# Two-layer graph attention on 8 cores: first loads split over two issuing engines, layer 2 weights prepared later

## The chip, the cores and the metric

One Trainium2 chip, eight NeuronCores, one batch element of eight on each. The metric is the device time of the slowest core, in microseconds (us). TensorE is PE (PEld is its weight load), VectorE is DVE, ScalarE is ACT, GpSimd is POOL and SyncE is SP.

## The reference

Each batch element has `x` of 1024 rows by 256. Layer 1 is a linear attention under a shared adjacency matrix, layer 2 an eight-head softmax attention with biases. Both add their input and are followed by a layer norm.

```python
def layer_1(x, adjacency, Wq, Wk, Wv):
    q, k, v = x @ Wq.T, x @ Wk.T, x @ Wv.T
    rel = adjacency.T * (q @ k.T)
    rel = rel / norm(rel, axis=2, keepdims=True)
    return rel @ v
def layer_2(x, adj, Wq, bq, Wk, bk, Wv, bv, Wo, bo):      # 8 heads of 32
    q, k, v = [(x @ W + b) in heads for W, b in ...]
    scores = q @ k.T / sqrt(32) + (1 - adj) * -1e9
    return softmax(scores) @ v @ Wo + bo
x = layernorm(x + layer_1(...)); x = layernorm(x + layer_2(...))
```

## The kernel before

Everything is written by hand: each engine has one instruction stream (`block.sync`, `block.gpsimd`, `block.tensor`, `block.scalar`, `block.vector`), and semaphores order them. Nothing is scheduled by a planner. The host passes `x` and its transpose. The 1024 rows are 8 tiles (`T`) of 128; `HALF` is 512 columns, and half `h` stands for 4 tiles.

To keep precision, a matrix product is made in three passes over a high part (a copy rounded by ACT) and a low part (the difference, by DVE). So most operands pass ACT (`high_...`) and then DVE (`low_...`) before PE takes them.

The order of PE's work in layer 1:

- **Setup** (L552): the product of Wq and Wk into `A0`, from `w0`, 8 matmul records.
- **`values0(0)`** (L544, `wv0T,xT`): the values of tiles 0 to 3, as two jobs "v0". They need Wv (`wv0_in`, then ACT L841 and DVE L978) and the first two pairs of `xT` (`xT_in[0]`, `xT_in[1]`, then ACT L837 and DVE L973).
- **`project_g(0)`** (L564), **`values0(1)`** (L544) with pairs 2 and 3 of `xT`, then **`rel_tiles(0)`** (L544, `G,xT`, 48 matmuls), whose first one starts what is called here the rel stage.
- During the rel stage DVE multiplies each tile by the mask (`rf`, L1020, waiting for `adj_in`) and makes the low part (`rel`, L1012), ACT makes the high part and the square (L867, L871), and POOL adds the squares (L440). The sum gives the norm (`norm_columns`, L603).
- **The first output stage**, `out_tiles(0)`, 4 tiles of 24 matmuls. DVE adds each to `xs` (L1042) and takes statistics (L1046); POOL then makes `rstd` (L413, L415). Meanwhile ACT turns half of the mask into negatives (L877).
- The same for half 1, with `turn_x1(0)` and the projections of layer 2 (`project_qk`, L642) in between. These need `w1`, the split weights of layer 2 (`w1_high`, `w1_low`).

Layer 2's attention follows, from about 93 us to the end; the change does not touch it.

The weights of layer 2 arrive in `w1in`. In the kernel before it lies in the space of `pt`. DVE scales its query part by `QSCALE` (L994), ACT rounds the three parts (L859), and DVE makes the low parts (L999). All of this stands between `project_g(0)` and the rel stage. SP issues all of the loads, in the order of its code. POOL clears `QS` and `KS0` (L429) at the start; `QS` is first filled by a DMA in layer 2, behind `stacks_ready`.

Of the kernel before, what the change touches and what calls it, by code (L numbers as in the profile page):

```python
# [24 lines left out]
ALU = mybir.AluOpType  # L25
ACT = mybir.ActivationFunctionType
F32 = mybir.dt.float32
# [104 lines left out]
def build(nc, x, xt, adj, wq0, wk0, wv0, wq1, bq1, wk1, bk1, wv1, bv1, wo1, bo1, out):  # L132
    with ExitStack() as ctx:
        def sb(name, shape, dt=F32):
            return ctx.enter_context(nc.sbuf_tensor(name, shape, dt))
# [40 lines left out]
        qhi = QO = sb("QO", [P, HG, N])  # L176
        qlo = sb("qlo", [P, HG, N])
        k0 = sb("k0", [P, 2, N])
        QS = sb("QS", [P, 2, HPG, GQ])
        KS0 = sb("KS0", [P, HPG, N])  # L180


# [45 lines left out]
        rT = k0[:, 1, 0:GQ]  # L228


        w0, w1in = [pt[:, 0, k, 0:6].rearrange("p (w c) d -> p w c d", c=C) for k in range(2)]


        passed = sem("passed")
# [93 lines left out]
        def alone(eng, signal, value):  # L328

            eng.wait_ge(signal, value)  # L330
            eng.sem_inc(passed, 1)

        def load_k(sp, hg, cols, inc):

            for j in range(HPG):
                for r in range(HPG if hg else PARTS):
                    sp.dma_start((KS1 if hg else KS0)[r * HD:(r + 1) * HD, j, cols],
                                 (k1 if hg else k0)[j * HD:(j + 1) * HD, r % 2, cols]).then_inc(ks_in[hg][j], inc)
# [17 lines left out]
        @block.sync  # L356
        def _(sp):

            for c in range(C):
                for w, src in enumerate((wq0, wk0)):  # L360
                    sp.dma_start(w0[:, w, c], wview(src)[:, c]).then_inc(w0_in[c], 16)
            sp.dma_start(w0[:, 2], wview(wv0)).then_inc(wv0_in, 16)
            for p in range(PAIRS):
                cols = slice(2 * p * P, 2 * (p + 1) * P)
                sp.dma_start(xTin[:, :, cols], xTv[:, :, cols]).then_inc(xT_in[p], 16)
            for w, src in enumerate((wq1, wk1, wv1)):
                sp.dma_start(w1in[:, w], wview(src)).then_inc(w1_in, 16)
            for dst, src in ((bqc, bq1), (bkc, bk1)):
                for c in range(C):
                    sp.dma_start(dst[:, c:c + 1], src[c * P:(c + 1) * P].rearrange("(p a) -> p a", a=1)) \  # L370
                      .then_inc(w1_in, 16)

            for h in range(2):
                cols = slice(h * HALF, (h + 1) * HALF)
                for k in range(ADJ):
                    tiles = slice(k * T // ADJ, (k + 1) * T // ADJ)
                    sp.dma_start(negmask[:, tiles, cols], adjv[:, tiles, cols]).then_inc(adj_in[h][k], 16)
                if h == 0:
                    sp.dma_start(xs[:], xv).then_inc(x_in, 16)
            sp.dma_start(wo[:], wview(wo1)).then_inc(wo_in, 16)  # L380
            for dst, src in ((bvb, bv1), (bob, bo1)):
                sp.dma_start(dst[:], row(src).to_broadcast([P, D])).then_inc(wo_in, 16)
            first, second = slice(0, HALF), slice(HALF, N)

            sp.wait_ge(drained, 1 + done(("qk", 0, 0)))
            sp.wait_ge(stacks_ready, 2)
            load_k(sp, 0, first, 16)
            sp.wait_ge(drained, 1 + done(("qk", 0, 1)))
            load_first_q(sp)

            sp.wait_ge(drained, 1 + done(("qk", 1, 0)))
            load_k(sp, 0, second, 16)

            sp.wait_ge(drained, 1 + done(("qk", 1, 2)))
            load_k(sp, 1, slice(0, N), 32)

            for g in range(2, GROUPS):


                sp.wait_ge(scores, 1 + (g - 1) * UPG)  # L400
                load_q(sp, g)


            for n, (first, end) in enumerate(OUT_TILES):
                sp.wait_ge(*((y_pool, POOL_TILES[first]) if first in POOL_TILES else (y_ready, OUR_TILES[n])))
                sp.dma_start(ov[:, first:end], x1[:, first:end]).then_inc(out_done, 16)
            sp.wait_ge(out_done, 16 * len(OUT_TILES))
# [10 lines left out]
        def _(pool):  # L418
# [6 lines left out]
                               pattern=[[-1, P]], channel_multiplier=1).then_inc(consts, 1)  # L425


            for stack in (QS, KS0):
                pool.memset(stack[:], 0.0).then_inc(stacks_ready, 1)  # L429

            def add_squares(h):

# [10 lines left out]
            for h in range(2):  # L443
                tiles = slice(h * TH, (h + 1) * TH)

                add_squares(h)

                pool.wait_ge(nsq_ready, h + 1)
                pool.tensor_tensor(rnorm[:, tiles], nsq[:, tiles], mhalf[:, tiles], ALU.pow) \
                    .then_inc(rnorm_ready, 1)  # L450


                for k, part in enumerate((tiles,) if h == 0 else (slice(TH, T - 1), slice(T - 1, T))):
                    inverse_deviation(pool, h + k, part).then_inc(rstd_ready, 1)
                if h == 0:

                    alone(pool, rstd_ready, 1)
                    for t in range(2):
                        pool.tensor_scalar(x1[:, t], x1[:, t], mv[:, t, 0:1], rstd[:, t:t + 1],
                                           ALU.subtract, ALU.mult).then_inc(x1_ready, 1)  # L460
# [358 lines left out]
        def _(act):  # L819
# [17 lines left out]
                    act.activation(xT[:, 0, c, cols], xTin[:, c, cols], ACT.Copy).then_inc(xT_high, 1)  # L837


            act.wait_ge(wv0_in, 16)  # L840
            act.activation(wv0T[:, 0], w0[:, 2], ACT.Copy).then_inc(wv0_high, 1)  # L841
            high_xT(0)
# [5 lines left out]
            def high_v0(h):  # L848
                for p in range(h * T // 4, (h + 1) * T // 4):
                    high_half(v0h[:, 2 * p:2 * p + 2, :].rearrange("p t d -> p (t d)"), ("v0", p))  # L850
# [2 lines left out]
            for m in range(C):  # L853
                high_half(G[:, 0, m, :], ("G", 0, m))

            act.wait_ge(w1_in, 16 * (3 + 2 * C))
            act.wait_ge(q_scaled, 2)
            for w in range(3):
                act.activation(w1[:, w, 0], w1in[:, w], ACT.Copy).then_inc(w1_high, 1)  # L859
            high_v0(1)  # L860

            def rel_high(h, tiles):

# [9 lines left out]
            def negate_mask(h):  # L873

                cols = slice(h * HALF, (h + 1) * HALF)
                act.wait_ge(drained, 1 + done(("rel", h, T - 1)))
                act.activation(negmask[:, :, cols], negmask[:, :, cols], ACT.Identity,  # L877
                               bias=maskc[:], scale=-MASK).then_inc(mask_ready, 1)
# [14 lines left out]
            for m in range(C):  # L893
                high_half(G[:, 0, m, :], ("G", 1, m))
            negate_mask(0)
            rel_high(1, range(TURN_AT))
            high_x1T(0)
            rel_high(1, range(TURN_AT, T))
# [54 lines left out]
        def _(dve):  # L953
# [31 lines left out]
            def low_v0(h):  # L985
                for p in range(h * T // 4, (h + 1) * T // 4):
                    pair = [w[:, 2 * p:2 * p + 2, :].rearrange("p t d -> p (t d)") for w in v0]
                    low_half(pair[1], pair[0], ("v0", p))

            low_v0(0)  # L990

            dve.wait_ge(w1_in, 16 * (3 + 2 * C))
            for what in (w1in[:, 0], bqc[:]):
                v.tensor_scalar(what, what, QSCALE, None, ALU.mult).then_inc(q_scaled, 1)  # L994
            for m in range(C):
                low_half(G[:, 1, m, :], G[:, 0, m, :], ("G", 0, m))
            for w in range(3):
                dve.wait_ge(w1_high, w + 1)
                v.tensor_tensor(w1[:, w, 1], w1in[:, w], w1[:, w, 0].bitcast(F32), ALU.subtract) \  # L999
                    .then_inc(w1_low, 1)  # L1000
            low_v0(1)

            def low_x1T(h):
                for c in range(C):
# [26 lines left out]
            def norm_out(h):  # L1031

                dve.wait_ge(cols_ready, h + 1)
                v.tensor_copy(nsq[:, h * TH:(h + 1) * TH], PS[:, COLS, 0:TH]).then_inc(nsq_ready, 1)

            def residual(h):

                dve.wait_ge(rnorm_ready, h + 1)
                dve.wait_ge(x_in, 16)
                for i in range(TH):  # L1040
                    t = h * TH + i
                    v.scalar_tensor_tensor(out=x1[:, t], in0=fill_wait(("out", h, i))[:, 0:D],  # L1042
                                           scalar=rnorm[:, t:t + 1], in1=xs[:, t], op0=ALU.mult,
                                           op1=ALU.add).then_inc(drained, 1)
                    dve.wait_ge(drained, 1 + done(("out", h, i)))
                    v.bn_stats(stats[:, t], x1[:, t]).then_inc(stat_step, 1)  # L1046

                    if i == TH - 1 or (h == 1 and i == TH - 2):
                        alone(dve, stat_step, t + 1)
                        for n in range(h * TH, t + 1) if h == 0 or i < TH - 1 else (t,):  # L1050
                            last = v.bn_aggr(mv[:, n], stats[:, n])
                        last.then_inc(var_ready, 1)
# [32 lines left out]
            for m in range(C):  # L1085
                low_half(G[:, 1, m, :], G[:, 0, m, :], ("G", 1, m))
            norm_out(0)
            residual(0)
            mask_rel(1)
            cut(0, (0, 1))  # L1090
# [154 lines left out]
```

## Time and profile before

| | |
|---|---|
| Median of 3 runs | 243.64 us (243.37 to 243.73) |
| Span of the profiled execution, core 7, the slowest | 241.7 us |
| Spans of the eight cores | 237.9 to 241.7 us |
| PE, DVE, ACT, POOL busy, share of the span | 93%, 76%, 66%, 31% |
| PE waits for loads, core 7 | 4.1 us for the weights of the setup |
| PE waits for DVE ahead of `values0(0)`, core 7 | 2.7 us |

The span is from a core's first instruction to its last. The profiled execution's own device time is not listed apart from its spans; its slowest span is 1.94 us shorter than the median of the runs. PE's busy share says little by itself, since its matmuls take longer at the lower clock and count as busy then too.

### The profile page before, as it was taken

Reading aid. Unit: us, or ns where it says so; the run is one execution under the profiler, and the core shown is the slowest. Engines: PE = TensorE matmul, PEld = TensorE weight load, DVE = VectorE, ACT = ScalarE, POOL = GpSimd, SP = SyncE. Lnnn points to the kernel's source line nnn. Section 1 sums busy time; section 2 is a strip of 40 time slices with the busy share of each in tenths; the row PEclk is TensorE's granted clock in tenths of the full one; section 3 lists DMA queues with packets and bytes.
Section 4 is the critical chain, followed back from the end, with each engine's and each line's share of the span. In section 5 each row is a group of like instructions: output and inputs, shape, how many; then the busy total and the mean of one; then the engine's idle time right before and its main releaser. Section 6 shows DMA issues by size and latency. Waiting matters only on the chain.

```text
span 241.7 us, 4717 instructions; the slowest of 8 cores (237.9 to 241.7 us)
## 1 busy us (share of the span) xinstructions
PE 224.8 (93%) x1774; PEld 166.6 (69%) x1774; DVE 184.2 (76%) x322; ACT 159.8 (66%) x277; POOL 74.4 (31%) x91
## 2 busy tenths in 40 slices
PE   3599999998799999889999999999999999999991
PEld 1499889986599897566666666666666666657771
DVE  0457996379954757999789789788898878996864
ACT  2536777045590225999888888989889877876710
POOL 9100496057360740006031031050220310461262
PEclk9999999999999999999999999999999999999997
DMA  6999920000014424961010010020110100001012
GB/s 129 277 295 312 308 71 3 3 0 0 0 35 102 106 51 104 214 151 51 1 48 20 5 48 15 14 56 3 33 33 4 43 24 0 0 3 46 0 46 87
DMA packets 14501, 16.55 MB, mean 68 GB/s; under 512 B 2960, under 2 KB 11152, under 8 KB 14480
## 3 DMA queue, kind: packets, MB, share of 16 engines
q1 hardware_dynamic: 14480, 16.26, 24.8%
q8 instruction: 14, 0.23, 0.4%
q14 instruction: 7, 0.06, 0.1%
HBM read 8.39 MB, written 1.05 MB: 39 GB/s over the span
## 4 chain that ended last, share of the span: by engine, by line
PE 74%; DVE 9%; POOL 5%; ACT 4%; DMA 3%; issue 2%; SPq 1%; POOLq 0%; DVEq 0%
PE PS L704 25%; PE PS L544 17%; PE PS L718 13%; PE PS L692 11%; POOL QO L440 5%; DMA xTin<-in_xT 3%; PE PS L642 3%; DVE nr L1111 2%; PE PS L738 2%; DVE rel L1012 2%; ACT nr L909 1%; PE PS L564 1%; DVE rf L1020 1%; PE PS L603 1%; DVE w L999 1%
## 5 line engine op out<-in xcount | busy, mean ns | idle before, releaser
L1111 DVE CUSTOM_DVE_ANT_0 nr<-PS,negmask 128x1024 f32<-128x1024 f32 x64 | 77.8, 1217 | 6.6 <-PE PS L692 5.0
L909 ACT ACTIVATE nr<-nr,least 128x1024 f32<-128x1024 f32 x64 | 73.4, 1147 | 2.8 <-DVE least L1111 2.6
L704 PEld LDWEIGHTS PS<-ident,nr 128*128 128x128 f32 x512 | 54.8, 141 | 28.2 <-issue 24.3
L704 PE MATMUL PS<-ident,nr 128*128 128x128 f32 x512 | 70.1, 279 | 2.0 <-ACT pt L939 1.3
L939 ACT ACTIVATE pt<-PS 128x512 f32<-128x512 f32 x64 | 38.0, 594 | 16.5 <-PE PS L704 15.8
L1196 DVE COPY pt<-PS 128x512 f32<-128x512 f32 x56 | 38.6, 689 | 8.9 <-PE PS L704 8.3
L692 PE MATMUL PS<-KS,QS 128*128 128x512 f32 x128 | 45.1, 433 | 0.0
L478 POOL TENSOR_TENSOR rrow<-rowsum,minus 128x8 f32<-128x8 f32 (+1 forms) x8 | 12.5, 1562 | 89.6 <-ACT nr L909 89.6
L718 PE MATMUL PS<-pt,vs 128*32 128x256 f32 x448 | 35.2, 390 | 0.0
L867 ACT ACTIVATE rel<-rf 128x512 fp32r<-128x512 f32 x16 | 10.1, 631 | 20.9 <-DVE rf L1020 20.9
L544 PE MATMUL PS<-v0h,rel 128*128 128x256 f32 x128 | 23.8, 284 | 0.0
L544 PE MATMUL PS<-G,xT 128*128 128x512 f32 x96 | 22.4, 391 | 0.0
L718 PEld LDWEIGHTS PS<-pt,vs 128*32 128x32 f32 x448 | 9.1, 108 | 18.4 <-issue 15.7
L544 PEld LDWEIGHTS PS<-v0h,rel 128*128 128x128 f32 x128 | 20.2, 192 | 0.1
L544 PEld LDWEIGHTS PS<-G,xT 128*128 128x128 f32 x96 | 17.8, 188 | 3.6
L692 PEld LDWEIGHTS PS<-KS,QS 128*128 128x128 f32 x128 | 19.5, 191 | 0.3
L440 POOL TENSOR_TENSOR QO<-QO,sq 128x512 f32<-128x512 f32 x12 | 17.6, 1463 | 6.4 <-ACT sq L871 5.3
L1012 DVE TENSOR_TENSOR rel<-rf,rel 128x512 fp32r<-128x512 f32 x16 | 17.9, 1131 | 0.5 <-ACT rel L867 0.4
L544 PE MATMUL PS<-v0l,rel 128*128 128x256 f32 x64 | 18.1, 283 | 0.0
L544 PEld LDWEIGHTS PS<-v0l,rel 128*128 128x128 f32 x64 | 12.3, 192 | 0.1
L909 ACT ACTIVATION_READ_ACCUMULATOR nr<-nr,least 128x1 f32 x64 | 12.3, 193 | 0.0
L1042 DVE SCALAR_TENSOR_TENSOR x<-PS,rnorm,xs 128x256 f32<-128x256 f32 x8 | 3.9, 484 | 11.0 <-PE PS L544 8.7
(101 smaller groups left out, 260.9 us busy)
## 6 DMA issues: line engine op xcount, KB each, us to landing
negmask<-in_adj SPq DMA_DIRECT2D x4, 1024.0 KB, 13.0
KS<-k SPq DMA_DIRECT2D x16, 128.0 KB
KS<-k SPq DMA_DIRECT2D x24, 64.0 KB, 2.0
QS<-QO SPq DMA_DIRECT2D x48, 32.0 KB, 1.9
xTin<-in_xT SPq DMA_DIRECT2D x4, 256.0 KB, 6.8
xs<-in_x SPq DMA_DIRECT2D x1, 1024.0 KB, 14.2
QS<-qlo SPq DMA_DIRECT2D x24, 32.0 KB, 1.9
out<-x SPq DMA_DIRECT2D x3, 256.0 KB, 2.2
```

The source lines that it names most:

```text
L440: pool.tensor_tensor(sums, sq[:, (i - 1) % SQ] if m == 1 else sums, sq[:, i % SQ], ALU.add) \
L478: pool.tensor_tensor(rrow[:, cols], rowsum[:, units], minus[:, cols], ALU.pow).then_inc(rrow_ready, 1)
L544: last = mm(to, stationary(r), moving(k), start=first and n == 0, stop=final and n == 2)
L692: last = mm(PS[:, 2 * (u % 2) + h], QS[:, g % 2, j, qi * P:(qi + 1) * P].bitcast(F32R), (KS1 if hg else KS0)[:, j, h * HALF:(h + 1) * HALF ...
L704: last = nc.tensor.transpose(PS[:, 4 + k, i * P:(i + 1) * P], nr[:, u % NRING, t * P:(t + 1) * P], ident[:])
L718: last = mm(PS[j * HD:(j + 1) * HD, SUMS, 0:GQ], vs[:, t, h * HD:(h + 1) * HD], pt[:, g % 2, j, t, :], start=(t == 0), stop=(t == T - 1))
L867: act.activation(rel[:, 0, m, :], rf[:, i % RF], ACT.Copy).then_inc(high, 1)
L909: act.activation(nr[:, u % NRING], nr[:, u % NRING], ACT.Exp, bias=least[:, u:u + 1], scale=-1.0, accum_out=rowsum[:, u:u + 1]).then_inc(p ...
L939: act.activation(pt[:, g % 2, j, 0:TH, qi * P:(qi + 1) * P], PS[:, 4].rearrange("p (t q) -> p t q", q=P), ACT.Copy).then_inc(pt_a, 1)
L1012: v.tensor_tensor(rel[:, 1, m, :], rf[:, i % RF], rel[:, 0, m, :].bitcast(F32), ALU.subtract).then_inc(rel_cut, 1)
L1111: v.tensor_tensor_reduce(out=nr[:, u % NRING], in0=PS[:, k:k + 2].rearrange("p k n -> p (k n)"), in1=negmask[:, q0 // P + qi], scale=1.0, ...
L1196: v.tensor_copy(pt[:, g % 2, j, TH:T, qi * P:(qi + 1) * P], PS[:, 5].rearrange("p (t q) -> p t q", q=P)).then_inc(pt_b, 1)
```

## The change

Three things are moved. (1) ACT issues the load of Wv and of pairs 0 and 1 of `xT`, ahead of its first computation; SP keeps the setup weights and pairs 2 and 3. (2) SP issues the loads of the layer 2 weights and biases behind the first half of the mask and `xs`. They go to a new `w1in`, which shares its space with `QS`; so `QS` is cleared by POOL after the last of the three low parts has been made. (3) The scaling and the split of these weights go from ahead of the rel stage to the first output stage: ACT's part behind `negate_mask(0)`, DVE's scaling behind `norm_out(0)`, and its three low parts one by one behind the statistics of output tiles 0 to 2.

```diff
-        QS = sb("QS", [P, 2, HPG, GQ])
+        QS, w1in = overlay(2 * HPG * GQ, [("QS", [P, 2, HPG, GQ], F32)], [("w1in", [P, 3, C, D], F32)])
...
+        def load_xT(eng, p):
+            cols = slice(2 * p * P, 2 * (p + 1) * P)
+            eng.dma_start(xTin[:, :, cols], xTv[:, :, cols]).then_inc(xT_in[p], 16)
+        def load_w1(sp):
+            for w, src in enumerate((wq1, wk1, wv1)):
+                sp.dma_start(w1in[:, w], wview(src)).then_inc(w1_in, 16)
...
-            sp.dma_start(w0[:, 2], wview(wv0)).then_inc(wv0_in, 16)
-            for p in range(PAIRS):
-                cols = slice(2 * p * P, 2 * (p + 1) * P)
-                sp.dma_start(xTin[:, :, cols], xTv[:, :, cols]).then_inc(xT_in[p], 16)
-            for w, src in enumerate((wq1, wk1, wv1)):
-                sp.dma_start(w1in[:, w], wview(src)).then_inc(w1_in, 16)
...
+            for p in range(PAIRS // 2, PAIRS):
+                load_xT(sp, p)
...
                     sp.dma_start(xs[:], xv).then_inc(x_in, 16)
+                    load_w1(sp)
...
-            for stack in (QS, KS0):
-                pool.memset(stack[:], 0.0).then_inc(stacks_ready, 1)
+            pool.memset(KS0[:], 0.0).then_inc(stacks_ready, 1)
...
+                if h == 0:
+                    pool.wait_ge(w1_low, 3)
+                    pool.memset(QS[:], 0.0).then_inc(stacks_ready, 1)
...
+            act.dma_start(w0[:, 2], wview(wv0)).then_inc(wv0_in, 16)
+            for p in range(PAIRS // 2):
+                load_xT(act, p)
             act.wait_ge(wv0_in, 16)
...
             negate_mask(0)
+            high_w1()
             rel_high(1, range(TURN_AT))
...
                     v.bn_stats(stats[:, t], x1[:, t]).then_inc(stat_step, 1)
+                    if h == 0 and i < TH - 1:
+                        low_w1(i)
...
             norm_out(0)
+            scale_q()
             residual(0)
```

SP's queue after the four loads of the setup weights; `pt` stands for the places of `w0` and `w1in` in its space. Before:

```order
L362 DMA pt<-in_L_gnn_Wv 128x2x256
L365 DMA xTin<-in_xT 128x2x256 x4
L367 DMA pt<-in_L_gnn_Wq 128x2x256
L367 DMA pt<-in_L_gnn_Wk 128x2x256
L367 DMA pt<-in_L_gnn_Wv 128x2x256
L370 DMA bqc<-in_L_gnn_bq 128x1 x2
L370 DMA bkc<-in_L_gnn_bk 128x1 x2
L377 DMA negmask<-in_adj 128x4x512 x2
L379 DMA xs<-in_x 128x8x256
```

SP's queue from the same place, after the change:

```order
L336 DMA xTin<-in_xT 128x2x256 x2
L383 DMA negmask<-in_adj 128x4x512 x2
L385 DMA xs<-in_x 128x8x256
L341 DMA w1in<-in_L_gnn_Wq 128x2x256
L341 DMA w1in<-in_L_gnn_Wk 128x2x256
L341 DMA w1in<-in_L_gnn_Wv 128x2x256
L344 DMA bqc<-in_L_gnn_bq 128x1 x2
L344 DMA bkc<-in_L_gnn_bk 128x1 x2
L383 DMA negmask<-in_adj 128x4x512 x2
```

Three loads have left SP's queue, and the seven loads for layer 2 stand behind the mask's first half and `xs`. The start of ACT's stream, before:

```order
L841 ACT_TABLE_LOAD
L841 ACTIVATE wv0T<-pt 128x512 [waits wv0_in]
L837 ACTIVATE xT<-xTin 128x256 [waits xT_in0]
L837 ACTIVATE xT<-xTin 128x256
L837 ACTIVATE xT<-xTin 128x256 [waits xT_in1]
```

ACT's start after the change:

```order
L850 DMA pt<-in_L_gnn_Wv 128x2x256
L336 DMA xTin<-in_xT 128x2x256 x2
L854 ACT_TABLE_LOAD
L854 ACTIVATE wv0T<-pt 128x512 [waits wv0_in]
L847 ACTIVATE xT<-xTin 128x256 [waits xT_in0]
```

The three loads come first, without a wait, and the table load comes behind them. DVE's stream in the first output stage, before, from the norm's columns to the third tile:

```order
L1034 COPY nsq<-PS 128x4 [waits cols_ready]
L1042 SCALAR_TENSOR_TENSOR x<-PS,rnorm,xs 128x256 [waits bank_filled,x_in,rnorm_ready]
L1046 BN_STATS stats<-x 128x6 [waits drained]
L1042 SCALAR_TENSOR_TENSOR x<-PS,rnorm,xs 128x256 [waits bank_filled]
L1046 BN_STATS stats<-x 128x6 [waits drained]
L1042 SCALAR_TENSOR_TENSOR x<-PS,rnorm,xs 128x256 [waits bank_filled]
```

The same stretch of DVE after the change:

```order
L1056 COPY nsq<-PS 128x4 [waits cols_ready]
L1017 TENSOR_SCALAR w1in<-w1in 128x512 [waits w1_in]
L1017 TENSOR_SCALAR bqc<-bqc 128x2
L1064 SCALAR_TENSOR_TENSOR x<-PS,rnorm,xs 128x256 [waits bank_filled,x_in,rnorm_ready]
L1068 BN_STATS stats<-x 128x6 [waits drained]
L1022 TENSOR_TENSOR w<-w1in,w 128x512 [waits w1_high]
L1064 SCALAR_TENSOR_TENSOR x<-PS,rnorm,xs 128x256 [waits bank_filled]
L1068 BN_STATS stats<-x 128x6 [waits drained]
L1022 TENSOR_TENSOR w<-w1in,w 128x512 [waits w1_high]
```

The two scalings now stand ahead of the first output tile, and one low part behind each tile's statistics.

## Rows read from the trace of the kernel before

**Rows 1.** Spans and mean granted clock of single cores

```profile
core 2: 237.9 us, clock 0.999
...
core 4: 239.9 us, clock 0.998
...
core 7: 241.7 us, clock 0.994
```

**Rows 2.** Chain that ended last, core 7: start, us on the chain, what

```profile
3.05 6.44 DMA xTin<-in_xT
...
21.15 1.80 DVE w L999 x3
...
29.04 1.58 POOL QO L440
```

**Rows 3.** Timeline, core 7: start us, us, instruction, [idle before <-releaser]

```profile
0.86 1.28 ACT L841 ACT_TABLE_LOAD   x1 [0.86 <-PEq L1234]
...
3.05 2.00 SPq L365 DMA_DIRECT2D xTin<-in_xT  x4
...
6.11 2.07 PE L552 MATMUL PS<-pt 128*128 128x256 f32 x4 [0.26 <-DMA pt<-in_L_gnn_Wk]
...
9.52 1.49 ACT L837 ACTIVATE xT<-xTin 128x256 fp32r<-128x256 f32 x4 [1.24 <-DMA xTin<-in_xT]
...
10.87 5.46 PE L544 MATMUL PS<-wv0T,xT 128*128 128x256 f32 x24 [2.69 <-DVE xT L973]
...
22.07 11.07 PE L544 MATMUL PS<-G,xT 128*128 128x512 f32 x48
```

**Rows 4.** Timeline of PE, core 2

```profile
9.48 3.04 PE L544 MATMUL PS<-wv0T,xT 128*128 128x256 f32 x24 [1.08 <-DVE xT L973]
...
17.97 2.22 PE L544 MATMUL PS<-G,xT 128*128 128x512 f32 x9
```

**Rows 5.** Timeline of PE, core 4

```profile
10.13 4.73 PE L544 MATMUL PS<-wv0T,xT 128*128 128x256 f32 x24 [1.99 <-DVE xT L973]
...
20.30 0.40 PE L544 MATMUL PS<-G,xT 128*128 128x512 f32 x1
```

**Rows 6.** Stretches, core 7: us, DVE busy, PEclk, DMA share, GB/s

```profile
4.00:5.00 1.00, 0.00 (x0) 1.00 0.41 141
...
9.00:10.00 1.00, 0.03 (x1) 1.00 1.06 372
```

**Rows 7.** Loads of `xTin`, issue to landing: core 0, then core 7

```profile
DMA to landing us min/median/max: 4.1/5.6/7.9
...
DMA to landing us min/median/max: 6.4/6.8/7.2
```

**Rows 8.** Line L544, core 7, 9 to 14.5 us: ns min/median/max

```profile
L544 PE MATMUL PS<-wv0T,xT x17: 415/415/550, 10.9 to 14.4; 128*128 128x256 f32 x17
```

**Rows 9.** Stretch, core 3: us, busy PE, PEld, DVE, ACT, POOL, PEclk, DMA

```profile
11.00:12.00 1.00, 1.00 (x6) 1.00 (x6) 0.97 (x3) 1.00 (x4) 0.00 (x0) 0.50 1.10 353
```

**Rows 10.** Timeline, core 7: work that moves, and its old and new cover

```profile
1.41 1.80 POOL L429 MEMSET QS<- 128x2048 f32 x1
...
17.61 0.42 DVE L994 TENSOR_SCALAR pt<-pt 128x512 f32<-128x512 f32 x1
...
20.21 1.68 ACT L859 ACTIVATE w<-pt 128x512 fp32r<-128x512 f32 x3
...
25.08 0.69 DVE L1020 TENSOR_TENSOR rf<-PS,negmask 128x512 f32<-128x512 f32 x1 [0.33 <-PE PS L544]
...
41.59 0.48 DVE L1042 SCALAR_TENSOR_TENSOR x<-PS,rnorm,xs 128x256 f32<-128x256 f32 x1 [1.15 <-POOL rnorm L449]
...
43.26 0.48 DVE L1042 SCALAR_TENSOR_TENSOR x<-PS,rnorm,xs 128x256 f32<-128x256 f32 x1 [0.73 <-PE PS L544]
```

**Rows 11.** Timeline, core 7: the end of the first output stage

```profile
46.66 0.43 DVE L1046 BATCH_NORM_STATS2 stats<-x 128x6 f32<-128x256 f32 x1
...
50.57 0.20 POOL L413 TENSOR_TENSOR rstd<-mv,eps 128x4 f32<-128x4 f32 x1 [9.02 <-DVE mv L1051]
...
51.23 0.63 ACT L867 ACTIVATE rel<-rf 128x512 fp32r<-128x512 f32 x1 [10.30 <-DVE rf L1020]
```

More of the change, by code:

```diff
@@ L228, in build @@
         rT = k0[:, 1, 0:GQ]
-        w0, w1in = [pt[:, 0, k, 0:6].rearrange("p (w c) d -> p w c d", c=C) for k in range(2)]
+        w0 = pt[:, 0, 0, 0:6].rearrange("p (w c) d -> p w c d", c=C)
         passed = sem("passed")
@@ L331, in alone @@
             eng.sem_inc(passed, 1)
+        def load_xT(eng, p):
[4 more added lines that the diff above has]
+                sp.dma_start(w1in[:, w], wview(src)).then_inc(w1_in, 16)
+            for dst, src in ((bqc, bq1), (bkc, bk1)):
+                for c in range(C):
+                    sp.dma_start(dst[:, c:c + 1], src[c * P:(c + 1) * P].rearrange("(p a) -> p a", a=1)) \
+                      .then_inc(w1_in, 16)
         def load_k(sp, hg, cols, inc):
@@ L361, in _ @@
                     sp.dma_start(w0[:, w, c], wview(src)[:, c]).then_inc(w0_in[c], 16)
-            sp.dma_start(w0[:, 2], wview(wv0)).then_inc(wv0_in, 16)
-            for p in range(PAIRS):
-                cols = slice(2 * p * P, 2 * (p + 1) * P)
-                sp.dma_start(xTin[:, :, cols], xTv[:, :, cols]).then_inc(xT_in[p], 16)
-            for w, src in enumerate((wq1, wk1, wv1)):
-                sp.dma_start(w1in[:, w], wview(src)).then_inc(w1_in, 16)
[L368 to L371, printed above, removed]
+            for p in range(PAIRS // 2, PAIRS):
+                load_xT(sp, p)
             for h in range(2):
@@ L854, in _, with high_w1 @@
                 high_half(G[:, 0, m, :], ("G", 0, m))
[L856 to L859, printed above, removed]
             high_v0(1)
+            def high_w1():
+                act.wait_ge(w1_in, 16 * (3 + 2 * C))
+                act.wait_ge(q_scaled, 2)
+                for w in range(3):
+                    act.activation(w1[:, w, 0], w1in[:, w], ACT.Copy).then_inc(w1_high, 1)
             def rel_high(h, tiles):
@@ L990, in _, with scale_q, low_w1 @@
             low_v0(0)
-            dve.wait_ge(w1_in, 16 * (3 + 2 * C))
-            for what in (w1in[:, 0], bqc[:]):
-                v.tensor_scalar(what, what, QSCALE, None, ALU.mult).then_inc(q_scaled, 1)
             for m in range(C):
                 low_half(G[:, 1, m, :], G[:, 0, m, :], ("G", 0, m))
-            for w in range(3):
+            low_v0(1)
+            def scale_q():
+                dve.wait_ge(w1_in, 16 * (3 + 2 * C))
+                for what in (w1in[:, 0], bqc[:]):
+                    v.tensor_scalar(what, what, QSCALE, None, ALU.mult).then_inc(q_scaled, 1)
+            def low_w1(w):
                 dve.wait_ge(w1_high, w + 1)
@@ L1000, in _ @@
                     .then_inc(w1_low, 1)
-            low_v0(1)
             def low_x1T(h):
```

## The prediction, made before the change was run

> **What bounds the kernel now.** I read the cores first, since the metric is the slowest one. Core 7 ends at 241.7 us, core 4 at 239.9, core 2 at 237.9 [rows 1]. Then I compared where PE begins the rel stage: 22.07 us on core 7 [rows 3], 20.30 on core 4 [rows 5], 17.97 on core 2 [rows 4]. From there to the end it is 219.6, 219.6 and 219.9 us. So the cores differ only in their first 22 us, and every us that the slowest core gains before the rel stage should reach the end, as long as nothing later starts to wait.
>
> The chain of core 7 tells what those 22 us are made of: it begins with 6.44 us for the first part of `xTin` [rows 2]. In the timeline PE finishes the setup at 6.11 + 2.07 = 8.18 us and then sits idle 2.69 us, until 10.87 [rows 3]. It waits for ACT and DVE, which waited for `xTin`: landed 9.5, ACT's copy at 9.52, PE 1.35 us behind it [rows 3].
>
> The second part is PE's clock. The first values take 5.46 us on core 7 for 24 matmuls, 4.73 on core 4, 3.04 on core 2 [rows 3 to 5]. The granted clock is shown as 0.50, that is 1.2 GHz, on core 3 with 6 matmuls begun in a us [rows 9]. Core 7 has 415 ns for one matmul [rows 8], so I take it that it ran at 1.2 GHz as well, though its clock is listed as 1.00 [rows 6]. From the first value matmul to the rel stage it takes 17.97 - 9.48 = 8.5 us on core 2, 10.2 on core 4, 11.2 on core 7. The late start and the low clock are two separate losses of the slow core.
>
> **(1) The loads issued by ACT.** ACT starts its table load at 0.86 us and then waits for Wv [rows 3]. Three issues before it cost 3 x 0.50 us (2.00 us for 4 issues on SP [rows 3]), so the table is loaded by about 3.7 us; ACT's first input comes much later, and this costs nothing. If the landing came so early that the cover was gone, it would cost at most those 1.5 us. The first part of `xTin` is issued at about 0.86 + 0.50 = 1.36 instead of 3.05 us, 1.7 us earlier.
>
> What it is worth depends on the DMA engines. Lower bound of the gain: the engines are the limit, and nothing lands earlier. Upper bound: the fastest load of this kind took 4.1 us [rows 7], which would land it at 5.5 us; then the setup's end (8.18) and not the landing holds PE, and the gain is 2.69. The share from 4 to 5 us is only 0.41 at 141 GB/s, where later stretches reach 372 [rows 6]. So there is room in the very time into which the load moves. I take the same 6.4 us from issue to landing as core 7 has now [rows 7]: landed at 7.8, PE at 7.8 + 1.35 = 9.15.
>
> The setup weights must not become later than that. They now share the engines with ACT's loads. Their last one landed at about 6.1, and the four matmuls behind it took 2.07 [rows 3]. A delay of up to 0.9 us fits into 9.15. I take **1.7 us** gained on core 7 (10.87 to 9.15).
>
> The Trainium skill ("DMA: Bandwidth & Descriptors", section "Issuing engines are not separate DMA queues") says that loads issued by several engines interleave on the same 16 DMA engines, and that only the issue time is saved. By that rule there is nothing in the move beyond the earlier issue; it speaks against any gain from a second queue as such, and it is the first rival below.
>
> **(2) The clock.** Now PE idles 2.69 us between setup and values. With values at 9.15 the gap is at most 1.0 us, less if the setup weights slip. Core 2, with 1.08 us idle, ran its values in 3.04 us [rows 4]. Core 4, with 1.99, did not [rows 5]. So the slowest core should get to the full clock earlier, counted from its first value matmul. But it is the worst of eight cores that counts, and I do not give all eight the 8.5 us of core 2. I take core 4's 10.2 in place of core 7's 11.2: **1.0 us**. Bounds: 0 (11.2 as now) and 2.7 (8.5).
>
> **(3) The split of the layer 2 weights leaves the time ahead of the rel stage.** DVE loses 0.42 us of scaling and 1.80 us of low parts, ACT 1.68 us [rows 2, 10]. The chain lists the low parts, so it looks like 1.8 us of gain. But the mask multiplication of tile 1 begins at 25.08, after DVE idled 0.33 us for PE [rows 10], and POOL's chain of additions, 1.58 us each [rows 2], can only start after tile 1 is squared. Tile 0 would begin about 0.5 us earlier, tile 1 would not. I take **0**. Upper bound: 0.3 where DVE's lateness passed through; lower bound 0.
>
> The weights themselves need no place in the queue ahead of the mask any more. The mask's first half, now issued ahead of them, lands earlier, where nobody waits for it.
>
> **(4) The same work in the first output stage.** DVE's scaling (0.42 and a small one) falls into the 1.15 us in which it waits for `rnorm` [rows 10]. ACT can round after its mask half and has 10.30 us idle there [rows 11]: 1.68 us, covered. The low parts are 0.6 us each. Behind tile 0's statistics, DVE is free from about 42.5 to 43.26, and idles 0.73 us there [rows 10]; this one just fits. If it does not, tile 1's residual is some 0.1 us late, and no PE bank is needed so soon. The next two have nearly 2 us each, between a tile's statistics at 46.66 + 0.43 and the next tile near 49. The weights must be there at 40.4: they now stand behind about 3 MB of mask and `xs`, but at the rates of rows 6 that is some 10 us of transfer after about 10 us, so 20 us in hand. Cost 0.
>
> POOL clears `QS` in 1.80 us [rows 10] after the third low part, about 47.1 + 0.7 = 47.8 us, so until 49.6; its next work is `rstd` at 50.57, for which it waits 9.02 us [rows 11]. 0.9 us of margin, cost 0. If the cover were gone, `rstd` and then PE's transposes of `x1` would be late by the excess, 1.8 us at most. At the start POOL's clearing becomes 1.8 us shorter, where it bounds nothing.
>
> **Sum.** On the profiled execution: rel stage at 9.15 + 10.2 = 19.35 instead of 22.07, that is 2.7 us less, span 239.0. The median of the runs is 1.94 us above this span, which I keep: **240.9 us**.
>
> **The rivals.**
>
> *Only the issue time is saved.* 1.7 us earlier, and the slowest core has the same bad clock as now: 243.64 - 1.7 = 241.9. For it: the worst of eight cores is counted, and the runs are close together (243.37 to 243.73), as if the worst always comes. It is also what the page cited above says of the loads. Against it: the gap on PE shrinks.
>
> *The clock comes with it.* All cores behave as core 2 does from the values on: 9.15 + 8.5 = 17.65, a rel stage 4.4 us earlier, 239.2. For it: setup and values become nearly one stretch of work. Against: it must hold on eight cores.
>
> *The loads are hidden by each other.* The engines' share is about 1 from 5 us on, and with two queues the setup weights and `xTin` each get half; `xTin` lands where it did. 243.6. For it: bytes ahead of the first `xTin` are about the same, 1 MB. Against: the 0.41 of rows 6.
>
> *The setup becomes the bound, and it is slower.* ACT's loads delay the last setup weight. Values begin 2.07 us behind it, so from a landing at 8.8 instead of 6.1 the change loses. At 9.4 the rel stage is 0.6 us later: 244.2. For it: these weights now wait for turns against ACT's three loads of 256 KB. Against: only half of 1.5 MB is in front, and a delay of 2.7 us is more than the whole of ACT's loads at 372 GB/s (2.1 us).
>
> **How the numbers follow.** The runs can tell 0.2% (0.5 us) from no change. Chances: my forecast 0.38, issue time only 0.27, clock with it 0.17, hidden 0.11, slower by the setup 0.07. Faster: the first three and a little of the fourth, 0.83. Same 0.09, slower 0.08. The range takes in the second rival (239.2) and reaches past the first towards no change: 239.0 to 243.2.
>
> **What would show it.** The rel stage of the slowest core near 19.4 us, and the end 219.6 us behind it. The first `xTin` landed near 7.8; PE's idle time ahead of the values below 1.1 us; the last setup weight below 7.1. The values' 24 matmuls in less than 5 us on the slowest core. In the output stage no new idle time of PE, the clearing of `QS` over before `rstd`. I am wrong if `xTin` still lands after 9, if the setup's second half starts after 8, or if some wait of PE between 40 and 65 us grows.

## The result

| | before | changed |
|---|---|---|
| Median of 6 runs, us | 243.52 (243.37 to 243.73) | 244.29 |
| Ratio of the times, 95% interval | | 1.003 (1.0018 to 1.0043) |
| Profiled execution: device time, slowest span, us | span 241.7 | 243.97, span 241.8 |
| Spans of the eight cores, us | 237.9 to 241.7 | 237.9 to 241.8 |

The changed kernel is 0.3% slower. The forecast was 240.9 us, 1.1% faster. One of the six runs of the changed kernel (258.82 us) had one die at a lower clock (two cores at 0.88); such runs are left out of every ratio, here and below, but not of the medians, and the other five here are 243.97 to 244.47. The profiled execution is the fastest of these five, so the loss of 0.3% is hardly in its spans (241.8 against 241.7 us); what it shows is where the forecast gain went.

The spans of all cores, with their mean granted clock, show a pattern that is weaker in the kernel before (there the pairs are 0.2, 2.5, 0.8 and 2.2 us apart):

```profile
core 0: 241.8 us, clock 0.998
core 1: 239.4 us, clock 0.992
core 2: 241.2 us, clock 0.997
core 3: 237.9 us, clock 0.995
core 4: 238.3 us, clock 0.996
core 5: 241.8 us, clock 0.996
core 6: 240.9 us, clock 0.996
core 7: 238.6 us, clock 0.997
```

In each pair of neighbours (0 and 1, 2 and 3, ...) one core is 2.3 to 3.5 us behind the other. The late ones are 0, 2, 5 and 6.

PE's timeline on core 0, one of the two slowest, answers to the rows of core 7 before [rows 3]:

```profile
5.28 2.05 PE L562 MATMUL PS<-pt 128*128 128x256 f32 x4 [5.28 <-DMA pt<-in_L_gnn_Wk]
10.30 2.08 PE L562 MATMUL PS<-pt 128*128 128x256 f32 x4 [2.98 <-DMA pt<-in_L_gnn_Wk]
11.82 4.88 PE L554 MATMUL PS<-wv0T,xT 128*128 128x256 f32 x24
16.54 2.96 PE L574 MATMUL PS<-xT,A 128*128 128x512 f32 x12
19.34 2.96 PE L554 MATMUL PS<-wv0T,xT 128*128 128x256 f32 x24
22.14 4.04 PE L554 MATMUL PS<-G,xT 128*128 128x512 f32 x17
```

The second half of the setup starts at 10.30 us instead of 6.11. The values start right behind it, at 11.82 instead of 10.87 (the ends of matmuls are modelled, so the rows overlap), and the rel stage at 22.14 instead of 22.07. The chain of waits, which began with `xTin` before [rows 2], begins with the last setup weight:

```profile
2.11 8.14 DMA pt<-in_L_gnn_Wk
...
10.30 2.08 PE PS L562 x4
12.38 4.32 PE PS L554 x24
```

On the pair's other core, core 1, the setup is one piece and the rel stage starts 3.9 us earlier:

```profile
5.56 4.13 PE L562 MATMUL PS<-pt 128*128 128x256 f32 x8 [5.56 <-DMA pt<-in_L_gnn_Wk]
9.13 3.69 PE L554 MATMUL PS<-wv0T,xT 128*128 128x256 f32 x24
...
18.26 2.00 PE L554 MATMUL PS<-G,xT 128*128 128x512 f32 x8
```

ACT on core 0 did what was forecast at first: it issued early, and Wv was there at 4.42 us. Then it waited 5.03 us for the first `xT` pair (ACTq are ACT's issues of DMAs):

```profile
0.86 0.42 ACTq L850 DMA_DIRECT2D pt<-in_L_gnn_Wv  x1
1.30 1.01 ACTq L336 DMA_DIRECT2D xTin<-in_xT  x2
2.35 1.28 ACT L854 ACT_TABLE_LOAD   x1 [2.35 <-issue]
4.42 0.63 ACT L854 ACTIVATE wv0T<-pt 128x512 fp32r<-128x512 f32 x1 [0.78 <-DMA pt<-in_L_gnn_Wv]
10.07 0.72 ACT L847 ACTIVATE xT<-xTin 128x256 fp32r<-128x256 f32 x2 [5.03 <-DMA xTin<-in_xT]
```

So on core 0 both the setup weights and the first pair came at 10 us. On the early cores 1, 3, 4 and 7 the pair did come early: ACT began with it at 6.17 to 6.43 us. On all eight cores the values no longer wait for `xT` but follow the setup, whose second half starts at 7.34 to 7.62 us on these four and at 10.10 to 11.30 on the others. So the four early cores begin their values at 8.86 to 9.14 us, near the 9.15 of the forecast; but the slowest core counts, and the late ones begin at 11.62 to 12.81. The DMA rows of core 0 (us; DVE busy, PEclk, DMA share, GB/s) answer to [rows 6]:

```profile
4.00:5.00 1.00, 0.00 (x0) 1.00 0.63 82
...
6.00:7.00 1.00, 0.00 (x0) 1.00 1.03 160
```

and the same two of core 1:

```profile
4.00:5.00 1.00, 0.00 (x0) 1.00 0.95 269
...
6.00:7.00 1.00, 0.12 (x1) 1.00 0.99 291
```

The room that I saw in the 0.41 at 141 GB/s of before was none. A hole like it is there, at 82 GB/s, with two queues full. Over 4 to 8 us the late cores 0, 2, 5 and 6 moved 136 to 165 GB/s and the early ones 243 to 265.

The trace also tells which queue was served. Core 0 from 4 to 6 us, with ACT's queue (q10, 0.79 MB in all, its three loads) above SP's (q1): packets, MB, share of the engines' time.

```profile
q10 hardware_dynamic: 211, 0.21, 66.2%
q1 hardware_dynamic: 68, 0.06, 13.1%
```

While the last setup weights, which are in SP's queue, were on their way, three packets of four were ACT's.

### The profile page after: what moved, and what is told of

Same layout as the page of the kernel before. It is cut to its first block, busy times and chain, and to the rows that moved or that the text cites. A ratio compares the mean times of both kernels' runs of the same rounds, so it can differ in the third digit from the quotient of the medians.

```text
span 241.8 us, 4717 instructions; the slowest of 8 cores (237.9 to 241.8 us)
## 1 busy us (share of the span) xinstructions
PE 222.3 (92%) x1774; PEld 164.7 (68%) x1774; DVE 184.4 (76%) x322; ACT 160.3 (66%) x277; POOL 74.6 (31%) x91
## 3 DMA queue, kind: packets, MB, share of 16 engines
HBM read 8.39 MB, written 1.05 MB: 39 GB/s over the span
## 4 chain that ended last, share of the span: by engine, by line
PE 77%; DVE 7%; POOL 5%; DMA 4%; ACT 3%; issue 2%; SPq 1%; POOLq 0%; DVEq 0%
PE PS L714 25%; PE PS L554 19%; PE PS L728 13%; PE PS L702 11%; POOL QO L446 5%; DMA pt<-in_L_gnn_Wk 4%; PE PS L652 3%; DVE nr L1136 2%; PE PS L748 2%; DVE rel L1034 2%; ACT nr L926 1%; PE PS L574 1%; DVE rf L1042 1%; PE PS L562 1%; PE PS L613 1%
## 5 line engine op out<-in xcount | busy, mean ns | idle before, releaser
L562 PE MATMUL PS<-pt 128*128 128x256 f32 x8 | 4.1, 670 | 9.3 <-DMA pt<-in_L_gnn_Wk 9.3
```

## The experiments

Each comparison is with the kernel before, run on the same chip in turn. The main quantity read from each trace is the start of the second half of the setup on the latest core. The last setup weight had landed by then; where PE waited for it, the start is its landing. It is 6.76 us in the kernel before (core 6, where PE did not wait; 6.11 on core 7 is the latest behind a wait) and 11.30 in the changed kernel (core 5, behind a wait). The theories A to E are named in the expectations.

### The loads back on SP

```diff
-            for p in range(PAIRS // 2, PAIRS):
+            sp.dma_start(w0[:, 2], wview(wv0)).then_inc(wv0_in, 16)
+            for p in range(PAIRS):
                 load_xT(sp, p)
...
-            act.dma_start(w0[:, 2], wview(wv0)).then_inc(wv0_in, 16)
-            for p in range(PAIRS // 2):
-                load_xT(act, p)
```

> The changed kernel with the three loads given back to SP, in the order of the kernel before; the later weights and the later split stay. Theory A (ACT's queue takes turns with the setup weights and makes their last part late): the last setup weight lands near 6 us again, PE starts the values by 11, and the time is that of the kernel before or up to 0.5 us less, 243.0 to 243.6. Theory B (the mask, which now follows at once, takes the bandwidth from the first loads): still slow, 244 or more, with the loads of xTin landing later than before.

Measured: 243.84 us, ratio 0.9983 (0.996 to 1.0007). The latest second half starts at 6.95 us (core 7, no wait; the latest behind a wait is 6.72 on core 6). With the queue given back, the weights are early again and the loss is gone, although the mask still follows at once, as theory A has it; the 243.0 to 243.6 expected with it was missed by 0.2 us. The later loads and the later split of the layer 2 weights are, by themselves, worth nothing that can be told.

### ACT's loads as the only edit

```diff
-            sp.dma_start(w0[:, 2], wview(wv0)).then_inc(wv0_in, 16)
-            for p in range(PAIRS):
+            for p in range(PAIRS // 2, PAIRS):
...
+            act.dma_start(w0[:, 2], wview(wv0)).then_inc(wv0_in, 16)
+            for p in range(PAIRS // 2):
+                load_xT(act, p)
             act.wait_ge(wv0_in, 16)
```

> The kernel before with the three loads on ACT's queue as the only edit; the layer 2 weights stay ahead of the mask. Theory A: as slow as the changed kernel, 244.0 to 244.6, the last setup weight at 8 to 10 us on the slowest cores, and pairs of cores (0 with 1, 2 with 3, ...) apart by 2 to 4 us. Theory B: no slower than before, since no mask packets follow at once, 242.5 to 243.6.

Measured: 244.36 us, ratio 1.0006 (0.9973 to 1.004), so the time against the kernel before decides nothing. Against the run with the loads back on SP, made on the same chip, it is longer: the runs that count in the ratios average 244.44 us here and 243.78 there, a difference of 0.7 us with an uncertainty of 0.6. The trace is plainer: the latest second half starts at 10.24 us (core 4), and one core of each pair is 2.0 to 3.5 us behind the other. PE on core 3, the slowest:

```profile
5.08 2.05 PE L555 MATMUL PS<-pt 128*128 128x256 f32 x4 [5.08 <-DMA pt<-in_L_gnn_Wk]
10.03 2.08 PE L555 MATMUL PS<-pt 128*128 128x256 f32 x4 [2.90 <-DMA pt<-in_L_gnn_Wk]
11.54 5.24 PE L547 MATMUL PS<-wv0T,xT 128*128 128x256 f32 x24
```

### The mask behind the layer 2 weights

```diff
             for p in range(PAIRS // 2, PAIRS):
                 load_xT(sp, p)
+            load_w1(sp)
...
-                    load_w1(sp)
```

> The changed kernel with the seven loads for layer 2 ahead of the mask again; ACT's loads and the late split stay. Theory A: as the changed kernel, 244.0 to 244.5, since what competes with the setup weights stays. Theory B: 0.7 us or more faster than the changed kernel, 243.6 or less. It also shows what the late split alone is worth, against the run with ACT's loads as the only edit: by my sum nothing, less than 0.3 us.

Measured: 244.57 us, ratio 1.0002 (0.9975 to 1.003); the latest second half starts at 12.62 us, in an execution of 245.52 us, the longest of those in the ratio. What follows in SP's queue is not the cause; theory B is out. The run differs from the one before it by the late split alone, and the two times are the same within what the runs can tell.

### One load on ACT instead of three

```diff
+            sp.dma_start(w0[:, 2], wview(wv0)).then_inc(wv0_in, 16)
-            for p in range(PAIRS // 2, PAIRS):
+            for p in range(1, PAIRS):
                 load_xT(sp, p)
...
-            act.dma_start(w0[:, 2], wview(wv0)).then_inc(wv0_in, 16)
-            for p in range(PAIRS // 2):
-                load_xT(act, p)
+            load_xT(act, 0)
```

> The changed kernel with only the first xT pair on ACT's queue; Wv and the second pair are back on SP. Theory A: the delay of the last setup weight goes with the bytes on the other queue. 256 KB instead of 768 KB: it lands at 7 to 8.3 us on the slowest core, between 6.8 (none on ACT) and 10 to 12 (three), and the time is 243.6 to 244.1. Theory C (a second queue as such is served badly): as late as with three loads.

Measured: 244.08 us, ratio 0.9998 (0.9971 to 1.0026). The latest second half starts at 7.93 us. With none, one and three loads on the other queue it is 6.8 to 6.95, 7.93, and 10.2 to 12.6 us: the delay grows with what is put there. The time itself does not resolve this step.

### ACT waits for the setup weights

```diff
+            act.wait_ge(w0_in[1], 32)
             act.dma_start(w0[:, 2], wview(wv0)).then_inc(wv0_in, 16)
```

> The changed kernel, where ACT waits for the last setup weight before it issues its three loads. Theory A: nothing takes turns with the setup weights but SP's xT pairs 2 and 3 and the mask, which stand behind them in the same queue: they land by 6.8 us. But ACT's loads then begin at 6 to 7 us against 2.5 MB on SP's queue; the first xT pair lands at 10 to 13 us, and the time is 244.5 or more. Theory C: the setup weights land late here too.

Measured: 252.31 us, ratio 1.0363 (1.0328 to 1.0399). The latest second half starts at 6.87 us, so a second queue does no harm to the weights once it holds nothing beside them. The price is paid by ACT's own loads, beside SP's mask: Wv took 9.7 us to land and the `xTin` pairs 12.1 (core 7):

```profile
5.83 2.07 PE L562 MATMUL PS<-pt 128*128 128x256 f32 x4 [0.35 <-DMA pt<-in_L_gnn_Wk]
19.70 2.69 PE L554 MATMUL PS<-wv0T,xT 128*128 128x256 f32 x11 [11.79 <-DVE xT L991]
```

### Both queues in the order of need

```diff
             for c in range(C):
-                for w, src in enumerate((wq0, wk0)):
-                    sp.dma_start(w0[:, w, c], wview(src)[:, c]).then_inc(w0_in[c], 16)
+                sp.dma_start(w0[:, 0, c], wview(wq0)[:, c]).then_inc(w0_in[c], 16)
+            sp.dma_start(w0[:, 2], wview(wv0)).then_inc(wv0_in, 16)
+            for p in (1, 3):
+                load_xT(sp, p)
...
+            for c in range(C):
+                act.dma_start(w0[:, 1, c], wview(wk0)[:, c]).then_inc(w0_in[c], 16)
+            for p in (0, 2):
+                load_xT(act, p)
```

> The changed kernel with both queues filled in the order of need: SP issues Wq's two parts, Wv, xT pairs 1 and 3, ACT issues Wk's two parts and xT pairs 0 and 2. Theory A: what mattered is what stands ahead of the setup weights; they land by 6 us, earlier than before since two queues issue them, PE starts the values at 8 to 10 us on the slowest core, and the time is 240.5 to 243.0. Theory B: no change against the changed kernel, 244. A third theory (C: two queues at once are served worse than one, whatever they hold): 244 or more, with low GB/s between 3 and 7 us.

Measured: 244.32 us, ratio 1.0008 (0.9982 to 1.0035). The setup weights were early (latest 6.17 us), as theory A said, but the 240.5 to 243.0 that it gave was a miss. On the slowest core the values start at 11.40 us, later than before, and wait for `xTin`:

```profile
6.12 2.08 PE L562 MATMUL PS<-pt 128*128 128x256 f32 x4 [0.40 <-DMA pt<-in_L_gnn_Wk]
11.40 5.46 PE L554 MATMUL PS<-wv0T,xT 128*128 128x256 f32 x24 [3.21 <-DVE xT L991]
```

Issuing from two engines has not brought the whole of the first megabyte any earlier. What can be chosen is what comes first.

### Rows of 2 KB

```diff
-            cols = slice(2 * p * P, 2 * (p + 1) * P)
+            cols = slice(2 * p * P, 2 * (p + 2) * P)
...
-            for p in range(PAIRS):
+            for p in range(0, PAIRS, 2):
                 load_xT(sp, p)
...
-                act.wait_ge(xT_in[p], 16)
+                act.wait_ge(xT_in[p - p % 2], 16)
```

This is the run with all loads on SP, with `xT` in two loads.

> The run with all loads on SP, but xT comes in two loads of 512 columns instead of four of 256, so that a packet is 2 KB instead of 1 KB. Theory A as to bandwidth in bytes: the first half lands when its second pair did before, values start up to 1 us later on fast cores, 243.6 to 244.3. Theory E (the rate is one of packets, not of bytes): both halves land earlier, values start at or before 10 us on the slowest core, 242.5 to 243.4.

Measured: 245.04 us, ratio 1.004 (1.0018 to 1.0062), the values at 12.23 us on the slowest core. It was slower than the 243.6 to 244.3 of theory A too. Fewer and longer packets did not land 512 KB as fast as 256 KB; theory E is out.

### Values first

If only the order can be chosen, what stands ahead of the values? Wq and Wk, half a megabyte, because PE does the setup first. The first values need neither. The run with all loads on SP is edited here:

```diff
+            sp.dma_start(w0[:, 2], wview(wv0)).then_inc(wv0_in, 16)
+            load_xT(sp, 0)
             for c in range(C):
                 for w, src in enumerate((wq0, wk0)):
                     sp.dma_start(w0[:, w, c], wview(src)[:, c]).then_inc(w0_in[c], 16)
-            sp.dma_start(w0[:, 2], wview(wv0)).then_inc(wv0_in, 16)
-            for p in range(PAIRS):
+            for p in range(1, PAIRS):
                 load_xT(sp, p)
...
-            values0(0)
+            values0((0,))
+            setup()
+            values0((1,))
             pe.wait_ge(setup_low, 1)
             project_g(0)
-            values0(1)
+            values0((2, 3))
```

> The run with all loads on SP, with two more edits: SP issues Wv and the first xT pair ahead of the setup weights, and PE does the values of tiles 0 and 1 ahead of the setup and those of tiles 2 and 3 behind it. Theory A (the first loads together are short of bandwidth, and only their order can be chosen): 0.5 MB instead of 1 MB stands ahead of the first values; they start at 7 to 8.5 us, PE then works without a gap over 1 us, and the rel stage of the slowest core starts 0.5 to 1.5 us earlier than before: 242.3 to 243.3. Theory D (PE's total work up to the rel stage, at the low clock, sets the end, so that its idle start now costs what the gap cost before): within 0.3 us of before.

Measured: **242.52 us, ratio 0.995 (0.9929 to 0.9972)**, inside what theory A gave; the first values came at 6.0 to 7.2 us, a little earlier than it said. PE on core 7, the slowest:

```profile
6.90 2.90 PE L556 MATMUL PS<-wv0T,xT 128*128 128x256 f32 x12 [6.90 <-DVE xT L993]
9.59 2.52 PE L565 MATMUL PS<-pt 128*128 128x256 f32 x8
11.76 1.76 PE L556 MATMUL PS<-wv0T,xT 128*128 128x256 f32 x12
13.53 3.06 PE L577 MATMUL PS<-xT,A 128*128 128x512 f32 x12
...
19.23 3.16 PE L556 MATMUL PS<-G,xT 128*128 128x512 f32 x13
```

PE starts 3.1 us later than on core 7 before, but has no gap after that. The granted clock's first recorded rise to full is at 10.86 us, inside the setup, and at 16.87 on core 7 before. The setup's 8 matmuls take 2.52 us; where they run in one piece before, on five cores, they take 3.75. The latest rel stage starts at 20.36 us (core 0), 1.7 us earlier than before. Not all of it reaches the end here, as the last section shows.

### The same with the early split

The edit is the one above, made in the kernel before; the layer 2 weights stay ahead of the mask and are split ahead of the rel stage.

> The kernel before with the values first (both the order of the loads and PE's order) as the only edit; the layer 2 weights are loaded and split where they were. If the late split is worth nothing, as my sum says, the time is that of the run with the values first, 242.2 to 242.9. If the earlier rel stage now meets DVE's 2.4 us of scaling and low parts, or the weights that have not landed, it is 0.5 to 2 us slower than that, with PE idle ahead of the rel stage.

Measured: 242.86 us, ratio 0.9946 (0.9922 to 0.997). The same as with the late split: moving the split was worth nothing here too.

### The same with one load on ACT

```diff
-            load_xT(sp, 0)
...
+            load_xT(act, 0)
             act.wait_ge(wv0_in, 16)
```

> The run with the values first, with the first xT pair issued by ACT as the only further edit, so that Wv and this pair, which the first values need together, are issued at once. Theory A (only what is needed first may take turns): the pair lands at 5 to 5.5 us, as with one queue or 0.4 us earlier, since bandwidth and not the issue limits it; within 0.4 us of the run with the values first, 242.1 to 242.9. If the issue time counts, 0.5 us faster than it, on all cores.

Measured: 243.4 us, ratio 0.9977 (0.9954 to 1.0): both of my numbers for it were missed, it is about 0.3% worse than with one queue (0.9946 in the run above, on the same chip). `xTin`'s first pair is used later, not earlier: ACT begins with it at 4.59 to 5.79 us on the eight cores in the run with one queue, and at 5.19 to 6.65 here. The slowest core of each, 7 there and 2 here:

```profile
5.54 0.72 ACT L853 ACTIVATE xT<-xTin 128x256 fp32r<-128x256 f32 x2 [0.20 <-DMA xTin<-in_xT]
```

```profile
6.45 0.72 ACT L852 ACTIVATE xT<-xTin 128x256 fp32r<-128x256 f32 x2 [2.01 <-DMA xTin<-in_xT]
```

Alone in its queue, the load takes turns with all that SP has issued, the setup weights too. Second in SP's queue, it is ahead of them. Wv, still first in SP's queue, suffers as well: ACT begins with it at 5.15 to 5.91 us on cores 0, 3, 4 and 7, and nowhere later than 4.71 with one queue.

### The change with PE's order alone

The edit is the part in PE of the values first, made in the changed kernel.

> The changed kernel, loads and all, with only PE's order changed: values of tiles 0 and 1, then the setup, then the values of tiles 2 and 3. Theory A: the late setup weights no longer hold back the values, but on the slowest cores the first xT pair lands at 9 to 10 us too, since it takes turns with them. The rel stage of the slowest core starts at 20.5 to 22 us, the time is 243.0 to 244.1, 0.2 to 1 us faster than the changed kernel, and slower than the run with the values first on one queue by 0.7 us or more. If PE's order were all that counts, it would reach that run's 242.5.

Measured: 245.83 us, ratio 1.0075 (1.0049 to 1.0101), slower than the changed kernel; I expected it to be a little faster, with the latest rel stage at 20.5 to 22 us, and it starts at 24.66. On core 4, the slowest, the first pair was there only at 10.40 us, and now PE does nothing until the values can start:

```profile
11.75 2.90 PE L554 MATMUL PS<-wv0T,xT 128*128 128x256 f32 x12 [11.75 <-DVE xT L994]
```

PE's order does not pay without the queue's order. The queue's order without PE's was not tried.

## Why the prediction was wrong, step by step

**What bounds the kernel: right.** From the rel stage to the end it is 219.6 to 219.7 us on seven of the eight cores of the changed kernel (219.6 to 220.2 before), and the two slowest cores are the two with the latest rel stage.

**(1) The loads on ACT: wrong, and this is the step that failed.** The term that failed is the setup weights' delay: I let it fit into 0.9 us of slack, and put the first values at 9.15 us behind an earlier `xTin`. On the four early cores that came out (8.86 to 9.14). On the late ones it did not: the last setup weight came 4.2 us later than on core 7 before (10.30 against 6.11 us), and 4.5 us latest against latest, so that the values started at 11.8 to 12.8 us on the two slowest cores, bound by the setup and not by `xTin`. The undo run gives 6.95 us again, the run with this edit alone 10.24, one load instead of three 7.93. I had the mechanism as the last rival and gave it 7%. What I did wrong was its price: I divided ACT's bytes by the 372 GB/s of a later stretch, 2.1 us for all of them, and took a single low row, 0.41 at 141 GB/s, for free room. Over 4 to 8 us core 7 before moved 185 GB/s, and core 0 of the changed kernel 165. If all of ACT's 768 KB go ahead of the last setup weight, these rates give 4.3 to 4.8 us, an estimate beside the 4.2 measured. The values also followed 1.5 us behind the start of the second half and not the 2.07 of the rival, so the change loses only from a landing at about 9.4 us, and the landing was later than that. Turn-taking is not the whole account: by 10.30 us SP's queue on core 0 had moved 1.14 MB, twice the setup weights, so a part of them was held up while later loads of the same queue passed; why is open. The whole row of stretches on the slowest core should have been read, not one low row and one high one.

The landing of the first pair was wrong too on the late cores: about 10 us instead of 7.8 on core 0 and 9.1 on core 5. On core 0 it took over 8 us from its issue, and not the 6.4 that I carried over.

**(2) The clock: near in size, on another ground.** I forecast 10.2 us from the first value to the rel stage on the slowest core instead of 11.2. It is 10.3 on core 0 and 9.3 on core 5. But I reasoned from an early `xTin` that shortens the gap between setup and values; here that gap is gone because the setup is late, and PE idles 2.98 us inside the setup instead, so that the agreement is in part luck. In the three traces without a gap ahead of the values (24 cores) the stretch is 8.6 to 10.7 us, 9.7 in the mean; in the six that have it and the old order of PE's work (48 cores) it is 8.5 to 11.3, 10.3 in the mean. That speaks for the shorter gap, but no run changes it alone.

**(3) The split leaves the time ahead of the rel stage: right, 0.** The undo run (0.9983, 0.996 to 1.0007) and the two runs with the values first (0.995 and 0.9946) show no gain from it, although the chain listed 1.80 us.

**(4) The work in the first output stage: right, 0.** DVE and POOL on core 0, which answer to [rows 10, 11]:

```profile
42.63 0.68 DVE L1022 TENSOR_TENSOR w<-w1in,w 128x512 fp32r<-128x512 f32 x1
43.33 0.48 DVE L1064 SCALAR_TENSOR_TENSOR x<-PS,rnorm,xs 128x256 f32<-128x256 f32 x1
...
47.80 1.81 POOL L460 MEMSET QS<- 128x2048 f32 x1 [6.07 <-DVE w L1022]
50.64 0.20 POOL L420 TENSOR_TENSOR rstd<-mv,eps 128x4 f32<-128x4 f32 x1 [1.03 <-DVE mv L1075]
```

The low part of tile 0 just fits ahead of tile 1. The clearing of `QS` starts at 47.80 as computed and leaves POOL 1.03 us of margin. PE's 219.7 us from the rel stage to the end on this core leave no cost to find.

**The page's rule.** "DMA: Bandwidth & Descriptors" of the Trainium skill, section "Queues, rings and completion order", has each DMA engine take turns between the queues that have work for it. The runs agree in this: the setup weights come later the more is on the second queue (6.95, 7.93 and 11.30 us with none, one and three loads on it, in the changed kernel). The shares were not even, with 211 packets of ACT's queue to 68 of SP's on core 0 from 4 to 6 us. What stands first in one of two queues no longer comes first.

## What to carry to other kernels

In these runs the order of a single queue acted as a priority, and a second queue gave it away. Before a load is moved to another engine to save issue time, add up the bytes of both queues ahead of the load that PE waits for, and divide by the rate of that very stretch on the slowest core. If the first loads are short of bandwidth, move first what the first useful work needs, and give PE that work first: here 0.5%, where the same kernels with a second queue gave less, nothing or a loss.

## What was not expected of the hardware

**Neighbouring cores share something.** The mean difference between the spans of the two cores of a pair (0 and 1, 2 and 3, ...) is 2.7 us over five runs of the changed kernel, 2.5 with ACT's loads as the only edit, 1.8 over 34 runs of the kernel before, and 0.8 and 1.1 in the two kernels with the values first. A second queue is not needed for it: with rows of 2 KB, all on SP, it is 2.8. In the changed kernel, which of the two is late changes from run to run, with 239.1 and 241.2 us for cores 0 and 1 in one and 242.3 and 238.6 in another. From 4 to 5 us core 0 moved 82 GB/s and core 1 269. What they share, and why one of them is served first, was not tried and stays open.

**A gap drops the clock on some cores only.** From the rel stage to the end it is 221.1 us on core 1 of the changed kernel instead of 219.7, and 221.0 to 221.2 on cores 1, 3, 5 and 7 of the run with the values first. The rows of core 7 in that run (us; PE busy, PEclk, DMA) show where:

```profile
60.00:62.00 2.00, 1.12 (x5) 1.00 0.00 0
62.00:64.00 2.00, 2.00 (x5) 0.52 0.00 0
64.00:66.00 2.00, 2.00 (x9) 0.63 0.00 0
```

PE waits there for the transposed `x1` and its low part, as it does in all of these kernels, but only on some cores the granted clock falls to about half (0.52 here, 1.2 GHz of 2.4) behind that wait; it costs 1.4 us. What decides on which core it falls was not tried, but the traces sort it. Take the time from the granted clock's rise at the start, as the trace records it (10.86 us on this core), to the rel stage (19.23). In the twelve traces other than the one with the early split and the values first, where the way from the rel stage to this wait is another, it is 7.9 to 8.4 us on all eight cores that drop, and outside of 7.94 to 8.41 on the 88 that do not. In the thirteenth one core drops at 7.73 and one at 8.39 does not. So it goes with when the wait comes, counted from the rise of the clock, and not with the wait's length (PE's two waits there are 0.69 and 0.88 us both on core 7, which drops, and on core 2 of the same run, which does not). This was sorted after the fact: no run moved the wait alone, and why it is so stays open. All nine cores that drop have odd numbers, and no even core came into that span, so this can't be told apart here. Either way, some of the 1.7 us that the values first gain ahead of the rel stage was lost again, and core 7, whose rel stage starts at 19.23 us, ends last.
